# Second layer of a two-layer transformer: expert sums, feature projections and router in another form

### What is the reference?

```python
xn = layernorm(x)                       # attention and experts both read xn
# attention: B=4, N=512 in the source; 16 heads of 8, 64 features
q, k, v = split(xn @ qkv_w.T + qkv_b)   # per head
def favor_features(data):
    dn = data / sqrt(8)
    comb = einsum('bhnd,md->bhnm', dn, proj) - 0.5 * sum(dn * dn)
    return exp(comb - max(comb)) / sqrt(64) + 1e-6
kv  = einsum('bhnm,bhnv->bhmv', favor_features(k), v)
out = (q_p @ kv) / (q_p . sum(k_p) + 1e-6) @ proj_w.T + proj_b
# experts: two cycles, 6 experts of which each token takes 2, and 2 shared ones
for j in range(2):
    gate = xf @ router_W[j] + router_b[j]
    ids = top_k(gate + gate_bias[j], 2)
    weights = softmax(where(selected, gate, -inf))
    h = xf @ Wup[e] + bup[e];  h = silu(h @ Wg[e] + bg[e]) * h
    combined = sum_e weights[:, e] * (h @ Wdown[e] + bdown[e])
    share_out = the same with the two shared experts, unweighted
    y = xf + combined + share_out
    xf = y * rsqrt(mean(y * y) + 1e-6) * norm_w[j]
x = x + attention + xf
```

### What was edited?

The weights of the routed experts are written to DRAM, one row of 512 for each expert, and read back spread over all partitions; VectorE multiplies the hidden values by them ahead of the down product, so that TensorE sums all eight steps in PSUM, and VectorE adds the residual once. Keys and queries are projected once for a run, split in an upper and a lower part, written to DRAM and read back so that one group of four heads' 32 rows stands three times on the partitions; the feature product is then one matmul of 256 columns for each of four groups. Query features of both tiles share one buffer. The router ranks each expert by pairwise comparison in place of two searches for the maximum. The factor 0.5 of silu moves from the down weights to the up bias and scale. The setup makes no composite weights any more.

```diff
-            def best(own, out):
-                rev = field(core, "rev_expert")[:, 0:E1].unsqueeze(1).broadcast_to([P, GROUP, E1])
-                over_top = top[:, :].unsqueeze(2).broadcast_to([P, GROUP, E1])
-                own.link(dve.tensor_reduce(top[:, :], gb[:, :, :], AX.X, ALU.max))
-                own.link(dve.tensor_tensor(eq[:, :, :], gb[:, :, :], over_top, ALU.is_equal))
-                own.link(dve.tensor_tensor(eq[:, :, :], eq[:, :, :], rev, ALU.mult))
-                own.link(dve.tensor_reduce(top[:, :], eq[:, :, :], AX.X, ALU.max))
-                own.link(dve.tensor_tensor(out, eq[:, :, :], over_top, ALU.is_equal))
...
+                other = gb[:, :, :].unsqueeze(2).broadcast_to([P, GROUP, E1, E1])
+                this = gb[:, :, :].unsqueeze(3).broadcast_to([P, GROUP, E1, E1])
+                pairs = above[:, :, :, :, :].rearrange("p t e s x -> p t (e s x)")
+                mask = lower_upper[:, :, :, :].rearrange("p e s x -> p (e s x)").unsqueeze(1).broadcast_to([P, GROUP, 2 * E1 * E1])
                 dve.wait_ge(read[GATE], r.b + 1 + BASE)
                 own.link(dve.tensor_tensor(gb[:, :, :], g[:, :, :], wide, ALU.add))
-                best(own, first[:, :, :])
-                own.link(dve.scalar_tensor_tensor(gb[:, :, :], first[:, :, :], -3e38, gb[:, :, :], ALU.mult, ALU.add))
-                best(own, second[:, :, :])
-                own.link(dve.tensor_tensor(eq[:, :, :], first[:, :, :], second[:, :, :], ALU.subtract))
-                own.link(dve.tensor_tensor(gb[:, :, :], g[:, :, :], eq[:, :, :], ALU.mult))
+                own.step(dve.tensor_tensor(above[:, :, :, 0, :], other, this, ALU.is_ge))
+                own.link(dve.tensor_tensor(above[:, :, :, 1, :], other, this, ALU.is_gt))
+                own.link(dve.tensor_tensor(pairs, pairs, mask, ALU.mult))
+                own.link(dve.tensor_reduce(rank[:, :, :], above[:, :, :, :, :].rearrange("p t e s x -> p t e (s x)"), AX.X, ALU.add))
+                own.link(dve.tensor_scalar(chosen[:, :, :], rank[:, :, :], 1.5, 0.5, ALU.is_lt, ALU.mult))
+                own.link(dve.scalar_tensor_tensor(lead[:, :, :], rank[:, :, :], 0.5, chosen[:, :, :], ALU.is_lt, ALU.subtract))
+                own.link(dve.tensor_tensor(gb[:, :, :], g[:, :, :], lead[:, :, :], ALU.mult))
...
-                own.link(dve.tensor_tensor(eq[:, :, :], eq[:, :, :], top[:, :].unsqueeze(2).broadcast_to([P, GROUP, E1]), ALU.mult))
-                dve.tensor_tensor(gb[:, :, :], first[:, :, :], second[:, :, :], ALU.add).then_inc(w_ready, 1)
-                dve.wait_ge(w_ready, 3 * r.b + 1 + BASE)
-                dve.tensor_tensor(gb[:, :, :], gb[:, :, :], eq[:, :, :], ALU.add).then_inc(w_ready, 1)
-                dve.wait_ge(w_ready, 3 * r.b + 2 + BASE)
+                own.link(dve.tensor_tensor(lead[:, :, :], lead[:, :, :], top[:, :].unsqueeze(2).broadcast_to([P, GROUP, E1]), ALU.mult))
                 dve.wait_ge(made[WT], r.b + BASE)
-                dve.tensor_scalar(w[:, r.side, :, 0:E1], gb[:, :, :], 0.5, None, ALU.mult).then_inc(w_ready, 1)
+                dve.tensor_tensor(w[:, r.side, :, 0:E1], lead[:, :, :], chosen[:, :, :], ALU.add).then_inc(w_ready, 1)
...
+                if x < NS:
+                    dve.wait_ge(down_made, 8 * r.b + x - 1 + BASE)
+                    dve.scalar_tensor_tensor(h2[:, x % 2], th[:, x % 2], 1.0, gh[:, x % 2],
+                                             ALU.add, ALU.mult).then_inc(h2_ready, 1)
                     return
                 e = x - NS
-                dve.wait_ge(down_made, 8 * r.b + x + 1 + BASE)
-                dve.wait_ge(w_ready, 3 * r.b + 3 + BASE)
-                for t in range(GROUP):
-                    dve.wait_ge(acc_step, SUMS * r.b + 4 * e + 1 + t + BASE)
-                    dve.scalar_tensor_tensor(acc[:, r.side, t, :], ps_d[:, tiles(t)], w[:, r.side, t, e:e + 1], acc[:, r.side, t, :],
-                                             ALU.mult, ALU.add).then_inc(acc_step, 1)
+                dve.scalar_tensor_tensor(gh[:, x % 2], th[:, x % 2], 1.0, gh[:, x % 2],
+                                         ALU.add, ALU.mult).then_inc(full_ready, 1)
+                dve.wait_ge(full_ready, E1 * r.b + e + 1 + BASE)
+                dve.wait_ge(wide_in[e % WIDE], 32 * r.b + 16 + 16 * (e // WIDE) + BASE)
+                dve.wait_ge(down_made, 8 * r.b + x - 1 + BASE)
+                dve.tensor_tensor(h2[:, x % 2], gh[:, x % 2], wide_w[:, e % WIDE, :], ALU.mult).then_inc(h2_ready, 1)
+            def gather(r):
+                dve.wait_ge(down_made, 8 * r.b + STEPS + BASE)
+                dve.tensor_tensor(acc[:, r.side], cur[:, r.side, r.cyc], ps_d[:, :].rearrange("p (t d) -> p t d", d=P),
+                                  ALU.add).then_inc(acc_step, 1)
...
+            def lower_rows(r):
+                for u in range(2):
+                    dve.wait_ge(kq_upper, 2 * r.b + u + 1 + BASE)
+                    dve.wait_ge(lo_out, 16 * r.b + BASE)
+                    dve.scalar_tensor_tensor(kq_lo[:, u, :], ps_c[:, N * u:N * u + 2 * P], field(core, "qkb")[:, 2 * u:2 * u + 1],
+                                             kq_hi[:, u, :].bitcast(F32), ALU.add, ALU.subtract).then_inc(kq_read, 1)
...
+            def restack(r):
+                sp.wait_ge(kq_upper, 2 * r.b + 2 + BASE)
+                carry_wait(core, sp)
+                sp.wait_ge(rows_in, 48 * r.b + BASE)
+                carry_wait(core, sp)
+                sp.dma_start(kq_dram[0], kq_hi[:, :, :].rearrange("p a n -> p (a n)").bitcast(F32)).then_inc(hi_out, 16)
+                sp.wait_ge(kq_read, 2 * r.b + 2 + BASE)
+                carry_wait(core, sp)
+                sp.dma_start(kq_dram[1], kq_lo[:, :, :].rearrange("p a n -> p (a n)").bitcast(F32)).then_inc(lo_out, 16)
+                sp.wait_ge(c_made, CJ * r.b - CJ + Q1 + 1 + BASE)
+                carry_wait(core, sp)
+                for j, (half, out_sem) in enumerate(((0, hi_out), (0, hi_out), (1, lo_out))):
+                    sp.wait_ge(out_sem, 16 * r.b + 16 + BASE)
                     carry_wait(core, sp)
-                    sp.dma_start(out[:, bass.ds((2 * i + side) * GROUP, GROUP), :], res[:, side]).then_inc(written, 16)
-                    sp.wait_ge(written, 16 * (2 * i + side) + 16 + BASE)
+                    sp.dma_start(rows[32 * j:32 * j + 32].rearrange("p g a n -> p g (a n)").bitcast(F32),
+                                 kq_dram[half].rearrange("(g p) n -> p g n", p=32)).then_inc(rows_in, 16)
+            def spread(r):
+                for u in range(WIDE):
+                    sp.wait_ge(wide_in[u], 32 * r.b + BASE)
                     carry_wait(core, sp)
+                sp.wait_ge(read[WT], r.b + 1 + BASE)
+                carry_wait(core, sp)
+                sp.dma_start(wide_dram[:, :], wt[0:E1, :]).then_inc(wide_out, 16)
+                sp.wait_ge(wide_out, 16 * r.b + 16 + BASE)
+                carry_wait(core, sp)
+                for e in range(E1):
+                    before = 8 * r.b - 8 + STEPS - WIDE + e if e < WIDE else 8 * r.b + NS + e - WIDE
+                    sp.wait_ge(h2_ready, before + 1 + BASE)
+                    carry_wait(core, sp)
+                    sp.dma_start(wide_w[:, e % WIDE, :], wide_dram[e:e + 1, :].broadcast_to([P, N])).then_inc(wide_in[e % WIDE], 16)
...
+            def upper_rows(r):
+                act.wait_ge(kq_made, r.b + 1 + BASE)
+                act.wait_ge(hi_out, 16 * r.b + BASE)
+                for u in range(2):
+                    act.activation(kq_hi[:, u, :], ps_c[:, N * u:N * u + 2 * P], ACT.Identity,
+                                   bias=field(core, "qkb")[:, 2 * u:2 * u + 1]).then_inc(kq_upper, 1)
...
+            def keys_queries(r):
+                pe.wait_ge(c_read, CJ * r.b - CJ + Q1 + 1 + BASE)
+                for u in range(2):
+                    last = pe.matmul(ps_c[:, N * u:N * u + 2 * P], kqt[:, u, :], curt[:, r.side, 0, 2 * P * r.cyc:2 * P * r.cyc + 2 * P],
+                                     start=True, stop=True)
+                last.then_inc(kq_made, 1)
 
             def comb(r, i):
                 job, kq, t = FEATURES[i]
                 pe.wait_ge(c_read, CJ * r.b + job + BASE)
-                for j in range(2):
-                    cols = slice(512 * j, 512 * j + 512)
-                    product(pe, ps_c[:, cols], tokens(r, t)[1:], (wp_hi[:, kq, cols], wp_lo[:, kq, cols]), stop=False)
-                    last = pe.matmul(ps_c[:, cols], ones[:, :], bp[:, kq, cols], start=False, stop=True)
+                pe.wait_ge(rows_in, 48 * r.b + 48 + BASE)
+                for g in range(4):
+                    last = pe.matmul(ps_c[:, 4 * M * g:4 * M * g + 4 * M], rows[:, g, kq, tiles(t)], stack_p[:, :],
+                                     start=True, stop=True)
                 last.then_inc(c_made, 1)
...
-            def turn_q(r, t):
+            def turn_q(r, t, nxt=None):
                 job = TQ1 if t else TQ0
```

(109 more changed lines are left out.)

65 lines of the change are left out of this document (28 added, 37 removed).

### What did one profiled run look like?

How to read it: one execution, slowest core, us unless ns; L and a number is a source line. 1 busy time by engine, 2 the same in 40 slices (tenths; PEclk the granted TensorE clock), 3 DMA queues, 4 the chain that set the end, 5 groups by cost and what they waited for, 6 DMA issues and landing times.

```text
span 2253.3 us, 46581 instructions
## 1 busy us (share of the span) xinstructions
PE 1914.3 (85%) x13374; PEld 1442.1 (64%) x13374; DVE 1856.2 (82%) x4658; ACT 1125.4 (50%) x1766; POOL 588.3 (26%) x826
## 2 busy tenths in 40 slices
PE   7123999999999968779989989889899899899897
PEld 7101655665555537657767767777777677777775
DVE  6675888888888844369999999999989989999997
ACT  3001555555555544335655556555555556555564
POOL 3002344444444440040221312212211302213110
PEclk9999999999999989989999999999999999999999
DMA  6002333333333306500000000000000000000000
GB/s 239 15 0 66 106 105 105 100 105 105 105 105 105 103 15 168 154 10 1 10 11 1 15 7 6 10 7 6 10 7 6 15 2 8 14 1 15 6 1 10
DMA packets 111475, 105.95 MB, mean 47 GB/s; under 512 B 12832, under 2 KB 99744, under 8 KB 111056
## 3 DMA queue, kind: packets, MB, share of 16 engines
q1 hardware_dynamic: 107152, 95.38, 14.0%
q0 software_dynamic: 4160, 8.53, 1.3%
HBM read 49.66 MB, written 37.36 MB: 39 GB/s over the span
## 4 chain that ended last, share of the span: by engine, by line
PE 23%; DVE 21%; issue 9%; ACT 3%; DVEq 1%; POOL 0%; ACTq 0%; POOLq 0%
PE s_ps_d L1954 5%; DVE s_acc L1620 5%; DVE s_gh L1599 3%; DVE s_fmax L1635 3%; PE s_ps_c L134 3%; PE s_ps_c L136 2%; PE s_ps_c L1872 2%; PE s_ps_c L135 2%; DVE s_cur L1688 1%; PE s_ps_u L134 1%; DVE s_feat L1637 1%; PE s_ps_u L136 1%; PE s_ps_u L135 1%; PE s_ps_d L1963 1%; ACT s_feat L1758 1%
## 5 line engine op out<-in xcount | busy, mean ns | idle before, releaser
L813 DVE TENSOR_REDUCE a_mx<-a_ps_a 128x2 f32<-128x512 f32 x512 | 328.2, 681 | 74.0 <-PE a_ps_a L975 70.2
L909 ACT ACTIVATE a_ex<-a_ps_s 128x1024 f32<-128x1024 f32 x256 | 261.8, 1023 | 185.7 <-PE a_ps_s L996 182.6
L1954 PEld LDWEIGHTS s_ps_d<-s_down,s_h 128*128 128x128 f32 x2048 | 263.5, 192 | 82.9 <-DVE s_acc L1620 56.8
L1747 ACT ACTIVATE s_h<-s_ps_u,pack 128x512 f32<-128x512 f32 x256 | 176.0, 688 | 279.4 <-PE s_ps_u L136 279.4
L1954 PE MATMUL s_ps_d<-s_down,s_h 128*128 128x128 f32 x2048 | 277.1, 278 | 38.7 <-DVE s_acc L1620 38.7
L1752 ACT ACTIVATE s_th<-s_ps_g,s_half_b 128x512 f32<-128x512 f32 x256 | 174.8, 683 | 167.8 <-PE s_ps_g L136 167.3
L1620 DVE SCALAR_TENSOR_TENSOR s_acc<-s_ps_d,s_w,s_acc 128x128 f32<-128x128 f32 x768 | 214.9, 342 | 0.7 <-PE s_ps_d L1954 0.7
L975 PE MATMUL a_ps_a<-a_kz,a_qs 128*128 128x512 f32 x512 | 187.1, 431 | 23.0 <-DMA a_kz<-a_ks 12.6
L1599 DVE SCALAR_TENSOR_TENSOR s_gh<-s_ps_g,s_gate_b,s_h 128x512 f32<-128x512 f32 x256 | 190.3, 743 | 12.0 <-issue 11.7
L1604 DVE SCALAR_TENSOR_TENSOR s_h<-s_th,s_gh 128x512 f32<-128x512 f32 x256 | 181.7, 710 | 14.8
L1635 DVE TENSOR_REDUCE s_fmax<-s_ps_c 128x16 f32<-128x1024 f32 x128 | 155.9, 1218 | 44.8 <-PE s_ps_c L1872 44.6
(11 more groups left out here) (341 smaller groups left out, 4137.1 us busy)
## 6 DMA issues: line engine op xcount, KB each, us to landing
stack<-a_halves SPq DMA_DIRECT2D x64, 256.0 KB, 2.0
a_kz<-a_ks SPq DMA_DIRECT2D x256, 64.0 KB, 2.1
a_ks<-stack SPq DMA_DIRECT2D x96, 128.0 KB, 2.6
a_qs<-stack SPq DMA_DIRECT2D x96, 128.0 KB, 2.6
slots_in<-n_zero SPq DMA_DIRECT2D x8, 736.0 KB, 7.2
e_xs<-slots_in SPq DMA_DIRECT2D x23, 256.0 KB, 2.8
e_w<-pack_dram SPq DMA_DIRECT2D x46, 128.0 KB, 2.2
slots_out<-e_y SPq DMA_DIRECT2D x23, 256.0 KB, 2.3
```

Of the source, the lines that this page charges most:

```text
L813: dve.tensor_reduce(mx[:, r.par, t, 4 * g + 2 * jp:4 * g + 2 * jp + 2], ps_a[place % 2][:, :].rearrange("p (h k) -> p h k", h=2), AX.X, AL ...
L909: act.activation(ex[:, u % 2], ps_s[u % 2][:, :].rearrange("p (j q) -> p j q", j=4), ACT.Exp).then_inc(exped, 1)
L1747: act.activation(h[:, x % 2], ps_u[:, :], ACT.Identity, bias=step(x)[1]).then_inc(h_ready, 1)
L1954: last = pe.matmul(ps_d[:, tiles(t)], h2[:, x % 2, tiles(t)], down[:, step(x)[4], :], start=(x == 0 and t == 0) or x >= NS, stop=x >= NS, ...
```

### How long did it take before?

| | |
|---|---|
| time, median of 3 runs (lowest, highest) | 2261.19 us (2258.01, 2262.21) |
| profiled execution: its time, its span | 2255.16 us, 2253.3 us |
| busy, share of the span: TensorE, VectorE, ScalarE, GpSimd | 85%, 82%, 50%, 26% |
| mean granted TensorE clock | 0.986 of full speed |

### What happened to the run time?

Run time went down by 2.8%.

The changed kernel takes 2196.79 us (median of 4 runs, 2196.42 to 2200.28) against 2261.70 us before (2258.01 to 2262.23, runs of the same chip): a ratio of 0.972, 95% interval 0.9703 to 0.9737. That is 64.9 us less, 2.0 us for each of the 32 runs.

A forecast was written before the change was run, and what follows sets the result against it. It took VectorE and TensorE as nearly tied in the second layer. Terms of 3.0 + 1.3 - 1.5 = 2.8 us for each of 32 runs took about 90 us off 2261, giving 2170 us, range 2120 to 2222.

The forecast's parts named there:

- The weighted sums leave VectorE and products come back: On VectorE, weighted sums (6.7 us a run) and four adds (0.86 us) go; 4.8 us and 0.8 us come back.
- The router saves 1 us a run: In the router on VectorE, fewer links, though some on 144 or 288 elements, were estimated to save 1 us a run.
- VectorE's work falls by about 3.0 us a run: VectorE's net gain from sums, products, lower-part operations and router together: about 3.0 us a run.
- The wait ahead of the maximum goes: VectorE's wait ahead of the maximum, 1.3 us a run, should mostly go as TensorE loses half its feature-sum matmuls.
- The two DMA trips and the projection cost 1.5 us a run: New waits for the weights' two successive DMA trips and VectorE's wait for the key and query projection: 1.5 us a run.
- Slower if the two trips stay unhidden: Strongest contrary case: weights' DMA trips cost some 6 us a run against 4.3 gained, about 2315 us; slower given 0.09.

### Why was the prediction right in direction and range, and its gain too large?

The main cause of the gain: VectorE has less to do in every run, by the router as well as by the sums (34.16 us before and 32.14 after in a quiet run, the first of a pass of the loop), and TensorE, which ran level with it, was relieved in the same change (35.69 to 32.11 us), so that VectorE's saving reaches the end: the quiet run fell from 37.14 to 33.64 us. The expert sums alone brought 18 us, since a plain run of 36.3 us still held 35.6 us of TensorE's work; the feature product alone cost 5 us, mostly in the run that holds the loop's jump; both together brought 26 us, and the router by rank, put on top, 36 us more. With the loop written out in both kernels the whole change is worth 99 us (2241.4 to 2142.4); with the loop 65. That 99 is near the 90 forecast is partly luck: VectorE's saving was forecast too large (3.0 us a run, 2.0 in a quiet run) and the new waits too large as well (1.5 us, 0.4 seen), and the two misses nearly cancel. The router by rank was not run without the other parts, so its 36 us hold on top of them only.

Point by point, the forecast being 90 us from 2.8 us a run:

- *The weighted sums leave VectorE and products come back.* Right for each operation: 7.6 us a run went; six products measured 0.692 us each, the add 0.680 us, the two operations on the lower part 0.87 us together, against 4.8 and 0.8 us forecast.
- *The router saves 1 us a run.* Right as a saving of time: with the old router put back the kernel took 2232.4 us, 36 us more, and a quiet run 34.68 instead of 33.64 us. Of that, 0.74 us is busy time of VectorE (32.88 to 32.14 us), the rest idle time.
- *VectorE's work falls by about 3.0 us a run.* Mis-sized. Busy time per run, over 800 us, fell from 36.1 us (732.3 us in some 20.3 runs) to 34.4 (730.1 in some 21.2), so about 1.6 us; in a quiet run 2.0 us. The term that was too large is the sums': 2.8 us by the forecast's own figures, 2.0 us in a quiet run of the kernel with the sums alone (34.16 to 32.16 us). Operations that follow each other overlap at their ends in the trace: before, the groups add up to about 36.6 us in a quiet run in which VectorE is busy 34.16. And in 13 of 31 runs GpSimd's additions fall on the router's comparisons and stretch one from 0.30 to 1.43 us. The Trainium skill, page "SBUF — State Buffer", section "SBUF: two separate sides", says that a VectorE operation with two SBUF inputs and a GpSimd operation that reads SBUF hold a shared port pair one at a time; the trace agrees, with the comparison, begun 0.02 us after the addition, ending 0.17 us after it. Behind a stretched comparison TensorE stood still for 1.74 to 2.13 us, and the granted clock of the third run of a pass was 0.96 in six of seven. With six buffers for the weights in place of three, which moved the collision off the router, the stop was 1.3 us, the third run 38.1 us instead of 40.2 in most passes, and the kernel took 2177.9 us, 19 us less, of which 16 lie in the second and third runs. The forecast had no term for it.
- *The wait ahead of the maximum goes.* Right: from 26.9 us in 800 to none.
- *The two DMA trips and the projection cost 1.5 us a run.* This step failed. No wait of VectorE on a load shows in those 800 us, and the wait for the projection was 8.0 us in 21 runs, 0.4 us each. What I left out is the loop's end. The loop cost 17 us before and 54 us after, 37 us of difference, more than the 25 us by which the gain fell short; some 26 of the 37 lie in the six runs that hold the jump, and the rest mostly in the third runs, which the collision above lengthens too, so its 19 us and these 37 overlap. TensorE's gap at the jump, 1.7 to 1.9 us before, was 2.8 to 4.6 us after, and VectorE then waited up to 3.6 us for the values and 1.1 us for the upper part. The Trainium skill, page "Runtime: NRT & Kernel Launch", section "Instruction fetch mechanics", says that a taken branch out of the fetched window stalls until the target's instructions are loaded; the trace agrees: TensorE's and VectorE's gaps without a releaser stood at the jump, a load of 16 KB on the instruction queue q8 ended 1.6 to 2.0 us ahead of TensorE's restart at every jump of both kernels, and with the loop written out the gaps were gone and q8 had 12 loads fewer in either kernel (83 to 71 after), two for each jump.
- *Slower if the two trips stay unhidden.* Did not come: the weights have step 1 to step 3, and their load of 3.4 us fits.

Why TensorE's gap is longer: it was 1.3 to 1.7 us with the sums alone, whose spread loads run at the same place, and 3.2 to 3.6 us with the feature part alone, which has none. So it goes with the feature product, which leaves 0.7 us of queued matmuls ahead of the jump where eight matmuls, begun 0.23 us apart, stood. The instruction loads show how. With the long product, before and with the sums alone, a load begins 0.8 to 1.4 us ahead of the end of the matmuls, so that part of it is covered; with the short one, in the changed kernel and with the feature part alone, the last load begins 0.1 to 0.9 us behind that end. From the end of the load to the restart it is 1.6 to 2.0 us in all four. The three gaps of 4.3 to 4.6 us have two loads close together, the later of which takes 1.8 to 2.3 us instead of 0.9 to 1.1; why two go out there, and for which engine the first is, stays open.

### What carries over to other kernels?

Where two engines are within a few per cent of each other, price a change by what it takes from both; one half tried alone can measure as nothing, or worse. A jump has a price that grows when the engines have less queued ahead of it: look at the run that holds the jump by itself, since an average over runs hides it, and at the instruction loads of the DMA view. And a mean of busy time is not the price of an operation when another engine's collisions are in it: read a quiet run.

### What did the runs show of the hardware?

- With TensorE idle for 4.4 us at the jump the granted clock over the next 4 us was 0.50 of full speed, which is its lower level of 1.2 GHz; behind all six gaps of the changed kernel (2.79 to 4.58 us) it was 0.50 to 0.60. In the kernel before, behind gaps of 1.69 to 1.90 us, it stayed at 1.00 in five cases and was 0.67 in one. So the longer stop at the jump also slowed what followed it.
- In four kernels (before, sums alone, feature part alone, after), at all 24 jumps, TensorE started again 1.6 to 2.0 us after the end of the last 16 KB load on the instruction queue.
- More DMA traffic made unrelated fetches later: GpSimd's wait for its indirect loads rose from 1.8 to 3.2 us with three buffers for the weights, and was 1.8 us with six, at the same volume (198.6 MB in both). During one such wait of each kernel the DMA engines were busy 0.86 of the time with three buffers and 0.40 with six. How many loads ran at that moment mattered, not how many bytes in all.
- A two-input operation of VectorE took 4.8 times as long beside a GpSimd addition (1.43 us against 0.30).
